# A fused decoder layer: one TensorE loop body per group instead of per pair of groups, single U and inverse tiles, VectorE's products by quarters

**Profiler page.** The page is one execution under the profiler, slowest core; times in us unless marked ns, Lnnn a source line. Parts: engine busy times, 40 slices in busy tenths (PEclk is TensorE's granted clock), DMA queues, the critical chain, the costliest instruction groups (busy, mean ns, idle before and its releaser), DMA issues. The chain is left out here.

```text
span 709.5 us, 23868 instructions
## 1 busy us (share of the span) xinstructions
PE 581.0 (82%) x10043; PEld 355.5 (50%) x10048; DVE 567.1 (80%) x1781; ACT 347.4 (49%) x786; POOL 13.7 (2%) x26
## 2 busy tenths in 40 slices
PE   5899999998899989999877298996678544757996
PEld 2344444443444534444466277775666332545884
DVE  4047797996979988898979579766899988886995
ACT  1376563645546473654511154554123231756897
POOL 0000000000000000000000230000001000000000
PEclk9999999999999999999999699998558555556999
DMA  9001010100101002010100240002000000000113
GB/s 307 1 1 31 2 31 3 31 3 4 30 3 30 3 7 63 2 31 4 60 3 1 88 112 3 2 3 77 6 4 3 1 2 4 3 3 2 56 65 119
DMA packets 22481, 21.35 MB, mean 30 GB/s; under 512 B 1066, under 2 KB 20837, under 8 KB 22373
## 3 DMA queue, kind: packets, MB, share of 16 engines
q1 hardware_dynamic: 22373, 19.77, 9.1%
HBM read 15.58 MB, written 4.19 MB: 28 GB/s over the span
## 5 line engine op out<-in xcount | busy, mean ns | idle before, releaser
L176 PE MATMUL bank<-x_all 128*128 128x512 f32 x512 | 252.0, 618 | 13.4 <-DMA x_all<-in_x_t 7.8
L176 PEld LDWEIGHTS bank<-x_all 128*128 128x128 f32 x512 | 88.7, 192 | 90.5 <-issue 77.5
L1127 PE MATMUL b_bank<-wout,HG 128*128 128x256 f32 x176 | 45.5, 403 | 13.3 <-PEq L751 12.6
L1127 PEld LDWEIGHTS b_bank<-wout,HG 128*128 128x128 f32 x176 | 33.0, 198 | 19.4 <-issue 12.8
L1454 PE MATMUL c_bank<-tri,Zd 32*32 32x32 f32 x1472 | 29.8, 254 | 14.9 <-issue 13.1
L536 DVE TENSOR_TENSOR_SCAN S<-keep,lam 128x528 f32<-128x528 f32 x32 | 39.9, 1255 | 2.0 <-DVE St L605 1.2
L646 DVE TENSOR_TENSOR_SCAN H<-lam,E 128x528 f32<-128x528 f32 x32 | 40.2, 1257 | 1.1
L1501 PE MATMUL c_bank<-unit,Zd 32*32 32x32 bf16 x616 | 20.8, 193 | 23.6 <-DVE Zd L1732 19.1
L1692 DVE TENSOR_TENSOR_SCAN HG<-HG 128x65 f32<-128x65 f32 x92 | 32.4, 352 | 7.6 <-ACT HG L1608 4.4
L359 ACT ACTIVATE HG<-bank 128x512 f32 (+1 forms) x32 | 18.7, 594 | 38.1 <-PE bank L176 38.1
L1454 PEld LDWEIGHTS c_bank<-tri,Zd 32*32 32x32 f32 x1472 | 28.2, 174 | 17.2 <-issue 17.2
(11 more groups left out here) (254 smaller groups left out, 1244.2 us busy)
## 6 DMA issues: line engine op xcount, KB each, us to landing
x_all<-in_x_t SPq DMA_DIRECT2D x16, 256.0 KB, 3.1
x_all<-in_x_tok SPq DMA_DIRECT2D x8, 512.0 KB, 4.4
out_y<-x_all SPq DMA_DIRECT2D x8, 512.0 KB, 2.9
HG<-in_wlv_t SPq DMA_DIRECT2D x1, 2048.0 KB, 11.2
x_all<-in_win_t SPq DMA_DIRECT2D x1, 1024.0 KB, 5.1
ctxT<-in_ctx_t SPq DMA_DIRECT2D x1, 616.0 KB, 5.5
HG<-in_win SPq DMA_DIRECT2D x1, 512.0 KB, 6.5
wout<-in_wout_t SPq DMA_DIRECT2D x1, 512.0 KB, 7.3
```

What stands on the lines that cost most here:

```text
L176: return te.matmul(PJ[c][:, :], lhs, xT[:, par, k, :, :], start=(k == 0), stop=(k == KD - 1))
L1127: last = te.matmul(PO[n % 2][:, 0:D], token_tile(HG[:, c], i), wout[:, c, :], start=(c == 0), stop=(c == CT - 1))
```

**Starting point.**

- time, median of 3 runs (lowest, highest): 712.09 us (706.32, 718.13)
- time of the profiled execution: 711.32 us
- its span: 709.5 us
- granted clock of TensorE, mean: 0.888
- TensorE matmuls busy: 581.0 us (82%)
- VectorE busy: 567.1 us (80%)
- ScalarE busy: 347.4 us (49%)

**Reference program.**

```python
xi, z = jnp.split(jnp.einsum('btd,ed->bte', x, Win), 2, axis=-1)
lam = jnp.exp(-C * softplus(omega) * sigmoid(jnp.einsum('bti,ji->btj', xi, Wl) + bl))
v = jnp.einsum('bti,ji->btj', xi, Wv) + bv

def step(h_prev, inp):
    x_t, v_t, lam_t = inp
    vh = jnp.sum(v_t * h_prev, axis=-1, keepdims=True)
    vv = jnp.sum(v_t * v_t, axis=-1, keepdims=True)
    h = lam_t * (h_prev - 2.0 * v_t * (vh / vv)) + (1.0 - lam_t) * x_t
    return (h, h)
...
x = layernorm(x + einsum('btd,..', silu(z) * h, Wout))
x = layernorm(x + xattn(ctx, x))
x = layernorm(x + ffn(x))
```

**Modification.** U and Sd become single tiles; the exponentials that were written into U in place go into a tile of their own (Ex), in the place of the second U. TensorE's loop body holds one group: the half of the x tile is picked by the value of an inner loop's register, two small products on the idle tile are added per group in it, and one semaphore counts the loads of x. ScalarE's and VectorE's loops keep two groups per body. VectorE makes U, K and b in four parts each instead of two, in a new order between the steps of the chain. A part of U now waits for the q product of the same chunk of the group before. The diff also touches a fallback path that doesn't run with these inputs, which is left out here, as are two constants of a wait that follow the number of memsets.

```diff
@@ -78,7 +78,8 @@
         S = sb("S", [P, SEG, L1])
         V = [sb(f"V{i}", [P, SEG, L]) for i in range(2)]
         X = [sb(f"X{i}", [P, SEG, L]) for i in range(2)]
-        U = [homes[3].rearrange("p (s l) -> p s l", s=SEG), sb("U1", [P, SEG, L])]
+        U = homes[3].rearrange("p (s l) -> p s l", s=SEG)
+        Ex = sb("Ex", [P, SEG, L])
         KB = sb("KB", [P, SEG, 2, L])
         keep = sb("keep", [P, CB, L1])
         E = sb("E", [P, CB, L1])
@@ -91,7 +92,7 @@
         Tm = sb("Tm", [P, NCH, L])
         St = sb("St", [P, NCH, L])
         Ym = sb("Ym", [P, NCH, L])
-        Sd = [sb(f"Sd{i}", [P, NCH, B, L]) for i in range(2)]
+        Sd = sb("Sd", [P, NCH, B, L])
         qs = sb("qs", [P, 1])
         tab = sb("tab", [P, 3])
         idle = sb("idle", [P, L], BF16)
@@ -107,7 +108,7 @@
         wlv = HGf[:, 0:2 * CT * DI].rearrange("p (w i j) -> p w i j", w=2, i=CT)
         win_x = HGf[:, 2 * CT * DI:2 * CT * DI + CT * D].rearrange("p (i d) -> p i d", i=CT)
 
-        ld = {k: sem("ld_" + k) for k in ("in", "w", "small", "x0", "x1")}
+        ld = {k: sem("ld_" + k) for k in ("in", "w", "small", "x")}
         s_const, s_wc, s_wce, s_slope = sem("s_const"), sem("s_wc"), sem("s_wce"), sem("s_slope")
         pe = {k: sem("pe_" + k) for k in "lzvx"}
         ev = {k: sem("ev_" + k) for k in "lvxz"}
@@ -129,7 +130,7 @@
         def _(sp_):
             def load_x(g, par):
                 for k in range(KD):
-                    sp_.dma_start(xT[:, par, k], dram["x_t"][k][:, :, bass.ds(g * GT, GT)]).then_inc(ld[f"x{par}"], 16)
+                    sp_.dma_start(xT[:, par, k], dram["x_t"][k][:, :, bass.ds(g * GT, GT)]).then_inc(ld["x"], 16)
 
             sp_.dma_start(win_t[:, :, :], dram["win_t"].rearrange("(k p) n -> p k n", p=P)).then_inc(ld["in"], 16)
             load_x(0, 0)
@@ -139,12 +140,13 @@
             for k in ("tri", "eye", "quad"):
                 sp_.dma_start(cst[k][:], dram[k]).then_inc(ld["small"], 16)
 
+            sp_.wait_ge(ld["x"], 16 * KD)
             load_x(1, 1)
             sp_.dma_start(ahead["wout"][:], dram["wout_t"].rearrange("(c p) d -> p c d", p=P)).then_inc(ahead["ld_w"], 16)
             with sp_.Fori(1, NG // 2) as pair:
                 for par in range(2):
 
-                    sp_.wait_ge(pe["x"], (pair * 2 + (par - 1)) * CT)
+                    sp_.wait_ge(pe["l"], (pair * 2 + (par - 1)) * CT + 1)
                     load_x(pair * 2 + par, par)
 
             sp_.dma_start(ahead["ctxT"][:], dram["ctx_t"].rearrange("k p b s -> p k b s")).then_inc(ahead["ld_c"], 16)
@@ -167,13 +169,17 @@
 
         @block.tensor
         def _(te):
+            def at(par):
+
+                return slice(par, par + 1) if isinstance(par, int) else bass.ds(par, 1)
+
             def multiply(kind, par, c, k):
                 if kind in "lv":
                     lhs = wc[:, 0 if kind == "l" else 1, k, c * P:(c + 1) * P]
                 else:
                     o = DI * (kind == "z") + c * P
                     lhs = win_t[:, k, o:o + P]
-                return te.matmul(PJ[c][:, :], lhs, xT[:, par, k, :, :], start=(k == 0), stop=(k == KD - 1))
+                return te.matmul(PJ[c][:, :], lhs, xT[:, at(par), k].rearrange("p o b t -> p (o b) t"), start=(k == 0), stop=(k == KD - 1))
 
             def project(kind, G, par, c, k0=0, k1=KD):
                 if k0 == 0:
@@ -183,21 +189,23 @@
                         before.update(l=("z", 0), v=("l", 0))
                     if not (start and kind == "z"):
                         te.wait_ge(ev[before[kind][0]], CT * (G - before[kind][1]) + c + 1)
+                    if not isinstance(par, int) and (kind, c) in (("v", CT - 1), ("l", 0)):
+                        carry()
                     if kind == ("z" if start else "l") and c == 0:
-                        te.wait_ge(ld[f"x{par}"], (G - par + 2) * (8 * KD))
+                        te.wait_ge(ld["x"], (G + 1) * (16 * KD))
                 for k in range(k0, k1):
                     last = multiply(kind, par, c, k)
                 if k1 == KD:
                     last.then_inc(pe[kind], 1)
 
             def gram(G, par):
-                te.wait_ge(s_kb, 3 * (G + 1))
-                te.wait_ge(s_u, 2 * (G + 1))
+                te.wait_ge(s_kb, (NCH + 1) * (G + 1))
+                te.wait_ge(s_u, NCH * (G + 1))
                 for n in range(NCH):
                     for c in range(CT):
                         for b in range(B):
                             s = (n * CT + c) * B + b
-                            last = te.matmul(GR[L * b:L * b + L, 2 * L * n:2 * L * (n + 1)], U[par][:, s, :],
+                            last = te.matmul(GR[L * b:L * b + L, 2 * L * n:2 * L * (n + 1)], U[:, s, :],
                                              KB[:, s, :, :], start=(c == 0), stop=(c == CT - 1))
                 last.then_inc(pe_gram, 1)
 
@@ -229,7 +237,7 @@
                 h0 = H[n - 1]
                 for c in range(CT):
                     for b in range(B):
-                        last = te.matmul(CQ[L * b:L * b + L, 0:1], U[par][:, (n * CT + c) * B + b, :],
+                        last = te.matmul(CQ[L * b:L * b + L, 0:1], U[:, (n * CT + c) * B + b, :],
                                          h0[:, c * B + b, L:L1], start=(c == 0), stop=(c == CT - 1))
                 last.then_inc(pe_q, 1)
 
@@ -237,7 +245,7 @@
                 if n == 0:
                     te.wait_ge(s_t, TOPS * (g + 1))
                 te.wait_ge(s_qs, NCH * g + n + 1)
-                te.matmul(CP[:, 0:P], qs[:, 0:1].broadcast_to([P, P]), Sd[par][:, n, :, :],
+                te.matmul(CP[:, 0:P], qs[:, 0:1].broadcast_to([P, P]), Sd[:, n, :, :],
                           start=True, stop=True).then_inc(pe_p, 1)
 
             def early(n, part):
@@ -274,7 +282,7 @@
                                          start=(i == 0), stop=(i == CT - 1))
                     last.then_inc(s_wc, 1)
             te.wait_ge(s_wce, 4)
-            te.wait_ge(s_const, 10)
+            te.wait_ge(s_const, 9)
             for c in range(CT):
                 project("l", 0, 0, c)
             for c in range(CT - 1):
@@ -342,7 +350,13 @@
                 te.wait_ge(s_flag, 2)
                 te.matmul(GR[0:1, 0:1], rng[:, 1:2], keep[:, 0, 1:2], start=True, stop=True).then_inc(s_flag, 1)
 
-            group_loop(te, body, count_outside)
+            body(-1, 1, False, True, True)
+            with te.Fori(0, NG // 2 - 1) as pair:
+                with te.Fori(0, 2) as par:
+                    body(pair * 2 + par, par, True, True, True)
+            body(NG - 2, 0, True, True, False)
+            count_outside()
+            body(NG - 1, 1, True, False, False)
 
         @block.scalar
         def _(act):
...
@@ -395,15 +409,17 @@
 
                 act.activation(tab[:, i:i + 1], cst["eps"][:, 0:1], function)
 
-            def grow(G, par):
+            def grow(G):
                 act.wait_ge(s_scan, NCH * (G + 1))
+                if not (isinstance(G, int) and G == 0):
+                    act.wait_ge(s_u, NCH * G)
                 for c in range(CT):
-                    act.activation(seg(U[par], c), seg(S, c)[:, :, :, 0:L], ACT.Exp,
+                    act.activation(seg(Ex, c), seg(S, c)[:, :, :, 0:L], ACT.Exp,
                                    scale=slope[:, 0, c:c + 1]).then_inc(s_gex, 1)
 
             table(2, ACT.Exp)
             evac_v(0, 0, 0)
-            grow(0, 0)
+            grow(0)
             for c in range(1, CT - 1):
                 evac_v(0, 0, c)
 
@@ -472,9 +488,7 @@
                         normalize(n)
                     act.wait_ge(s_x1, EARLY_TILES)
                 if do_zl:
-                    if chain:
-                        act.wait_ge(pe_q, NCH * (g + 1))
-                    grow(g + 2, par)
+                    grow(g + 2)
                     for c in range(1, CT - 1):
                         evac_v(g + 2, par, c)
 
@@ -482,13 +496,13 @@
 
         @block.vector
         def _(dve):
-            consts = [(lam[0], 0.0), (lam[1], 0.0), (S, 0.0), (keep, 1.0), (E, 0.0), (Sd[0], 0.0), (Sd[1], 0.0), (idle, 0.0)]
+            consts = [(lam[0], 0.0), (lam[1], 0.0), (S, 0.0), (keep, 1.0), (E, 0.0), (Sd, 0.0), (idle, 0.0)]
             for i, (t, val) in enumerate(consts):
                 dve.memset(t[:], val).then_inc(s_const, 1)
             dve.wait_ge(s_const, len(consts))
             dve.memset(keep[:, :, 0:1], 0.0).then_inc(s_const, 1)
             dve.memset(cst["eps"][:, :], EPS).then_inc(s_const, 1)
-            dve.wait_ge(s_const, 10)
+            dve.wait_ge(s_const, 9)
 
             dve.wait_ge(ld["small"], 64)
             om = bias[:, 2, :]
@@ -536,39 +550,43 @@
                 dve.tensor_tensor_scan(flat(S, n), keep[:, :, :].rearrange("p s l -> p (s l)"), flat(lam[par], n),
                                        0.0, ALU.mult, ALU.add).then_inc(s_scan, 1)
 
-            def half(i):
```

(89 more changed lines are left out.)

**Estimate beforehand.** The prediction took TensorE and VectorE as both nearly full, each busy about 50 of 55 us. It added 6 us for jumps and 2 us for VectorE's new order to 712 us, giving 720 us, range 707 to 731 us.

**Effect.** Run time stayed within half a per cent, down by 0.42%.

| | before | after |
|---|---|---|
| median (lowest to highest), 22 runs each, side by side | 710.26 us (704.50 to 718.13) | 706.57 us (704.25 to 710.63) |
| time of the profiled execution | 711.32 us | 704.56 us |
| its span | 709.5 us | 702.8 us |

The ratio is 0.9958, with a 95% interval of 0.9938 to 0.9978: 0.4% faster, a small gain but clear of the noise. The forecast of 720 us had the wrong sign. The lowest times of the two kernels are alike (704.50 and 704.25 us); it is the middle and the highest that fell.

The account below looks back on a forecast made before the run.

Parts of the forecast that it names:

- Each jump back costs the chain some 2 us, three jumps more cost 6 us: TensorE's halved loop body jumps back five times instead of two; the three more lie on the chain: +6 us, the larger term.
- Both jumps together cost TensorE 4.9 us: Before the change, TensorE's two loop jumps cost it 4.9 us over three passes, of which VectorE's chain waited 4.1 us.
- The first quarter of K ends 0.7 us later in each group, half of which counts: +2 us: VectorE's first K quarter waits for ScalarE's reciprocal exponentials, ending 0.7 us later; 5 us over seven groups, half counted.
- The smaller parts' start-up costs some more: VectorE's smaller parts of U, K and b also cost some start-up; no size of its own was given.
- The other side: Strongest way to a faster result: jumping back in a half-length body costs nothing, the 4.9 us go away, about 707 us.

**Why the prediction was wrong.**

The main cause of the measured outcome is a sum of three terms, two of which cancel within what could be measured. TensorE's loop body of one group is no longer fetched anew in each pass, and TensorE no longer stops there behind the first: with the loop body of two groups put back alone, the kernel took 717.0 us, a ratio of 1.0068 to the kernel before where the change has 0.9958, so this is worth 1.1%, about 8 us. VectorE's quarters in their new order cost about as much: added alone to the kernel before, they gave 720.0 us against 712.9 us (+1.2%, interval 0.45 to 1.95%), and the quarters in the old order 713.2 us against 712.0 us (+0.2%, interval -0.15 to +0.57%). With the recurrence changed and the old fallback path kept, these two gave 0.9990 (0.9956 to 1.0025), nothing that can be measured. What is left is the handover behind the recurrence, where the fallback path's shorter code cut the wait for TensorE's sequencer from 12.6 to 8.4 us. With the fallback path changed alone the kernel took 709.4 us against 712.9 us (ratio 0.9966, interval 0.9927 to 1.0005), with the wait at 8.4 us; with 78 products that are never run added to TensorE's part of that path in the changed kernel, the wait was 12.7 us and the time 711.2 us against 710.0 us before, a ratio of 1.0012 (0.9979 to 1.0046). Without the short code the net gain of 0.4% is gone. The waits show this plainly and the times only just: two kernels that differed in 36 small products in TensorE's idle time had medians 3.5 us apart.

- **Each jump back costs the chain some 2 us, three jumps more cost 6 us.** This step failed, and set the sign. The stop was taken as the price of a jump. The runs show it as the price of a body that has to be fetched again. The changed kernel jumps back five times and stopped at none of these jumps; its only stop, of 1.4 us, was inside the first pass. With 608 small products a group added to the same loop, so that its body was as long as that of two groups, all five jumps stopped, for 2.3 to 2.9 us each, with a second stop of 1.2 to 1.7 us behind it. The instruction queue says the same: 28 packets between 126 and 340 us before, none in the change, 27 with the body of two groups put back, 41 with the long body. The Trainium skill, page "Runtime: NRT & Kernel Launch", section "Instruction fetch mechanics", states that TensorE holds 2,048 instructions, refilled in blocks of 16 KiB. The traces agree: bodies of about 1,200 matmuls and weight loads did not stop, bodies of about 2,400 did, and 1.39 MB in 85 packets are 16 KB each. The same section of the Trainium skill states that a taken branch whose target isn't in the current window of two blocks forces a fetch before execution goes on, and that kernels therefore prefer full unrolling. The traces do not agree with that for TensorE: with 256 instructions a block, as that section of the Trainium skill has it, a body of about 1,200 is longer than two blocks, and it jumped back without a packet; and the kernel with the more rolled loop is the faster one. The measurement decides.
- **Both jumps together cost TensorE 4.9 us.** True, but it was not all that the old body cost. The trace had a second row of issue waits, 4.0 us in three, at the first q product inside the body, with no jump next to it, which the forecast left out. Of these 8.9 us the changed kernel has 1.4 us left. The same comparison with nothing but the loop changed: with the body of two groups put back, the stops were 8.0 us, and the short body made the stretches in which the inverse is built 4.6 us shorter and those of the chain 0.9 us.
- **The first quarter of K ends 0.7 us later in each group, half of which counts: +2 us.** The size and the place were wrong. The wait ahead of K was 0.3 us a group at most. The second E product of a group came 4.95 to 5.11 us after the first in three of the seven groups of the changed kernel, no later than the 5.15 us of before, and 5.5 us after it in three, with the first group at 6.0 us. The forecast had read ScalarE's times in a group right behind the 3.39 us stop, where V came late: ScalarE began those exponentials 3.54 us after the first E product there, and 1.86 us after it in a group without a stop ahead. What it didn't see is the last quarter of b, moved behind the last chain step and ahead of KB, 0.7 us a group, and the wait of the first qs for its q product, behind which only a quarter of U is left to do (0.4 us in three groups). Over seven groups the new order lengthened the chain stretches, from a group's first E product to the mask on the gram products, by 4.7 us over the same quarters in the old order, and the time was 1.2% above that of before instead of 0.2%. No run parts the move of b's quarter from the two waits.
- **The smaller parts' start-up costs some more.** The direction was right and the size small: VectorE's chain stretches grew by 0.4 us a group, and 713.2 us against 712.0 us with the old order can't be told from no change.
- **The handover, left out.** The fallback path doesn't run with these inputs, so it was put down as no part of the case. Its code is still passed by all engines. With it changed alone TensorE's wait was 8.4 us, with the old path put back 12.6 us, and with only TensorE's skipped code as long as before 12.7 us.
- **The other side, a jump that costs nothing in a short body, with 707 us.** Its mechanism is the one that came true. The time is luck: it took the 4.9 us of stops off 712 us and left out the forecast's own +2 us, with which it comes to 709 us, and it had neither the handover (-4.2 us), nor the stops inside the body (4.0 us), nor the full price of VectorE's order (some 6 us in the traces, 7 us in the medians). These nearly cancel, and the kernel before itself came out at 710.3 us in 22 runs and not at 712.1 us.

What stays open: the kernel with the padded loop body waited 12.7 us at the handover although its fallback path is the short one. Moving that path by 192 or 120 instructions in the changed kernel did not bring this back (3.4 us on VectorE in both), and a long loop body alone doesn't either: with the body of two groups and the short path the wait was 8.4 us in two kernels. What the padded kernel has besides isn't known. And the change wasn't run with VectorE's old order. As an estimate, from the 4.7 us between the two orders, it would be the fastest of all; with a single U tile each part of U has to wait for the q product of its chunk, so that order can't be put back unaltered.

**What to carry to other kernels.**

An issue wait at a loop's jump back is to be read together with the instruction queue and with the length of the body before it is priced per jump: here the body of two groups stopped at its two jumps and once a pass inside as well, and the body of one group, with five jumps, at none of them. A piece of work moved to just ahead of what the next stage waits for delays that stage in every pass: here a quarter of b took 0.7 us there in each group. Code that never runs but is jumped over is part of a diff that changes time, here by 4.2 us. And times of a group in a loop are to be read from a group without a stop ahead of it.

**What the runs showed of the hardware.**

A loop whose TensorE body has about 1,200 matmuls and weight loads (41 to 44 us) ran five jumps without a stop and, behind its first pass, without a packet of the instruction queue; with about 2,400 it stopped for 1.1 to 3.4 us, up to twice a pass. Where all engines jump over the code between the recurrence and the cross attention, VectorE waited for TensorE's sequencer for 7.5 to 7.8 us with the longer version of TensorE's code there, in five traces, and 3.4 us with the shorter, in five, two of them with a loop body of two groups; the sixth with the shorter, with the padded body, had 7.7 us. And a stop can cost more than its length: the chain stretch right behind the 3.39 us stop of the kernel before took 23.81 us, against 22.54 us in the groups next to it, and 1.0 us of the difference is VectorE's wait for V, which TensorE had made late. The granted clock was 0.91 in the mean over 160 to 180 us there, where the change, which doesn't stop, has 1.00.
